# Second layer of a graph network's messages: three half-precision matmuls replaced by one 32-bit matmul

## What was changed

The gates keep their high and low halves. For the messages the two half-precision tiles are replaced by one 32-bit tile, hid_msg. ScalarE writes the ReLU of bank 1 to it, VectorE that of bank 2, each alone. In layer 2 each head and tile is one matmul of 32-bit operands, with the unsplit weights w2t. A new semaphore counts ScalarE's writes.

```diff
-        hid_hi = sb("hid_hi", [P, 2, PAIRS, 2, GROUP], F16)
+        hid_hi = sb("hid_hi", [P, 2, 2, GROUP], F16)
+        hid_msg = sb("hid_msg", [P, 2, PAIRS - 1, 2, GROUP], F32)
...
-        hid_lo = sb("hid_lo", [P, 2, PAIRS, 2, GROUP], F16)
+        hid_lo = sb("hid_lo", [P, 2, 2, GROUP], F16)
...
+            def relu_messages(g, s):
+
+                act.wait_ge(s_l1, g * PAIRS + 2)
+                act.activation(hid_msg[:, s, 0, :, :], ps_a[1][:, :, :], ACT.Relu).then_inc(s_msg, 1)
...
                 if more:
-                    relu(g + 1, 1 - s, 0)
+                    relu_gates(g + 1, 1 - s)
                 if not (fixed(g) and g < 1):
                     exponentials(g - 1, 1 - s)
                 if more:
-                    relu(g + 1, 1 - s, 1)
-                    relu(g + 1, 1 - s, 2)
+                    relu_messages(g + 1, 1 - s)
...
+            def relu_messages(g, s):
+
+                dve.wait_ge(s_l1, g * PAIRS + 3)
+                dve.tensor_scalar(hid_msg[:, s, 1, :, :].rearrange("p a g -> p (a g)"), ps_a_flat[2], 0.0, None,
+                                  ALU.max).then_inc(s_hid, 1)
...
                 if more:
-                    relu_low(g + 1, 1 - s, 0)
+                    relu_low(g + 1, 1 - s)
                 if begun:
                     weights(g - 1, 1 - s, (u - 1) % SLOTS)
                 if more:
-                    relu_low(g + 1, 1 - s, 1)
-                    relu_low(g + 1, 1 - s, 2)
+                    relu_messages(g + 1, 1 - s)
...
                     if not (fixed(g) and g < 1):
-                        pe.wait_ge(s_hid, g * PAIRS + (c - PAIRS + 1))
+                        if c == 1:
+                            pe.wait_ge(s_msg, g)
+                        else:
+                            pe.wait_ge(s_hid, 2 * g - (1 if c == 0 else 0))
...
                 for h in range(HEADS):
-                    if h % 2 == 0:
-                        pe.wait_ge(s_hid, g * PAIRS + (h // 2 + 2))
+                    if h == 0:
+                        pe.wait_ge(s_msg, g + 1)
+                    if h == 2:
+                        pe.wait_ge(s_hid, 2 * g + 2)
                     for t in range(TILES):
                         cols = slice(t * P, (t + 1) * P)
-                        last = split(ps_b[:, t, h * D:(h + 1) * D], hid_hi[:, s, 1 + h // 2, h % 2, cols],
-                                     hid_lo[:, s, 1 + h // 2, h % 2, cols], (w2_hi, w2_lo), h * D, (h + 1) * D,
-                                     stop=(h == HEADS - 1))
+                        last = pe.matmul(ps_b[:, t, h * D:(h + 1) * D], hid_msg[:, s, h // 2, h % 2, cols],
+                                         w2t[:, h * D:(h + 1) * D], start=False, stop=(h == HEADS - 1),
+                                         skip_group_check=True)
                 last.then_inc(s_l2, 1)
```

More of the change, by code:

```diff
@@ L177, in gnn_preln_kernel @@
         sign_out = [place_t[:, :, :].rearrange("p b t -> p (b t)"),
-                    hid_lo[:, :, :, :, :].rearrange("p s c a g -> p (s c a g)").bitcast(BF16)[:, 0:T]]
+                    hid_msg[:, :, :, :, :].rearrange("p s c a g -> p (s c a g)").bitcast(BF16)[:, 0:T]]
         inv = key[0][:, 0:3 * BLOCKS * HEADS].rearrange("p (k b h) -> p k b h", b=BLOCKS, h=HEADS)
@@ L238, in gnn_preln_kernel @@
         s_hids = sem("s_hids")
+        s_msg = sem("s_msg")
         s_scaled = sem("s_scaled")
@@ L458, in _, with relu_gates @@
                 turned(n, k)
-            def relu(g, s, c):
-                act.wait_ge(s_l1, g * PAIRS + c + 1)
-                act.activation(hid_hi[:, s, c, :, :], ps_a[c][:, :, :], ACT.Relu).then_inc(s_hids, 1)
+            def relu_gates(g, s):
+                act.wait_ge(s_l1, g * PAIRS + 1)
+                act.activation(hid_hi[:, s, :, :], ps_a[0][:, :, :], ACT.Relu).then_inc(s_hids, 1)
+            def relu_messages(g, s):
+                act.wait_ge(s_l1, g * PAIRS + 2)
+                act.activation(hid_msg[:, s, 0, :, :], ps_a[1][:, :, :], ACT.Relu).then_inc(s_msg, 1)
             def copy_feat(g, s):
@@ L509, in _ @@
             copy_feat(1, 1)
-            for c in range(PAIRS):
-                relu(0, 0, c)
+            relu_gates(0, 0)
+            relu_messages(0, 0)
             for g in HEAD:
@@ L778, in compare, with relu_low @@
                                   ALU.is_equal).then_inc(s_pick, 1)
[L780 to L784, removed]
+            def relu_low(g, s):
+                dve.wait_ge(s_hids, g + 1)
+                dve.scalar_tensor_tensor(hid_lo[:, s, :, :].rearrange("p a g -> p (a g)"), ps_a_flat[0], 0.0,
+                                         hid_hi[:, s, :, :].rearrange("p a g -> p (a g)"),
                                          ALU.max, ALU.subtract).then_inc(s_hid, 1)
+            def relu_messages(g, s):
+                dve.wait_ge(s_l1, g * PAIRS + 3)
+                dve.tensor_scalar(hid_msg[:, s, 1, :, :].rearrange("p a g -> p (a g)"), ps_a_flat[2], 0.0, None,
+                                  ALU.max).then_inc(s_hid, 1)
             def add_up(g, blk):
@@ L852, in step @@
                 if more:
-                    relu_low(g + 1, 1 - s, 1)
-                    relu_low(g + 1, 1 - s, 2)
+                    relu_messages(g + 1, 1 - s)
             for g in range(3):
                 compare(g, 0, g)
-            for c in range(PAIRS):
-                relu_low(0, 0, c)
+            relu_low(0, 0)
+            relu_messages(0, 0)
             for g in HEAD:
@@ L995, in layer2 @@
                                   skip_group_check=True)
-                pe.wait_ge(s_hid, g * PAIRS + 1)
+                pe.wait_ge(s_hid, 2 * g + 1)
                 for t in range(TILES):
@@ L999, in layer2 @@
                     for k in range(2):
-                        split(ps_b[:, t, VALS:VALS + HEADS], hid_hi[:, s, 0, k, cols], hid_lo[:, s, 0, k, cols],
+                        split(ps_b[:, t, VALS:VALS + HEADS], hid_hi[:, s, k, cols], hid_lo[:, s, k, cols],
                               (w2_hi, w2_lo), VALS + k * HEADS, VALS + (k + 1) * HEADS)
                 for h in range(HEADS):
-                    if h % 2 == 0:
-                        pe.wait_ge(s_hid, g * PAIRS + (h // 2 + 2))
+                    if h == 0:
+                        pe.wait_ge(s_msg, g + 1)
+                    if h == 2:
+                        pe.wait_ge(s_hid, 2 * g + 2)
                     for t in range(TILES):
                         cols = slice(t * P, (t + 1) * P)
-                        last = split(ps_b[:, t, h * D:(h + 1) * D], hid_hi[:, s, 1 + h // 2, h % 2, cols],
-                                     hid_lo[:, s, 1 + h // 2, h % 2, cols], (w2_hi, w2_lo), h * D, (h + 1) * D,
-                                     stop=(h == HEADS - 1))
+                        last = pe.matmul(ps_b[:, t, h * D:(h + 1) * D], hid_msg[:, s, h // 2, h % 2, cols],
+                                         w2t[:, h * D:(h + 1) * D], start=False, stop=(h == HEADS - 1),
+                                         skip_group_check=True)
                 last.then_inc(s_l2, 1)
```

## What the kernel has to compute

```python
def _lrelu(v):
    return jnp.where(v >= 0, v, NEG_SLOPE * v)
row, col = (edge_index[0], edge_index[1])
e = jnp.concatenate([x[row], x[col]], axis=-1)
g1 = _lrelu(jnp.einsum('ef,hgf->heg', e, gate_w1))
alpha = _lrelu(jnp.einsum('heg,hog->heo', g1, gate_w2))
w_edge = pos[col][None, :, None]
a = w_edge * jnp.exp(alpha)
seg = lambda t: jax.ops.segment_sum(t, row, num_segments=N_NODES)
rowsum = jax.vmap(seg)(a)
inv = 1.0 / rowsum + 1e-16
alpha_n = a * inv[:, row]
m1 = _lrelu(jnp.einsum('ef,hgf->heg', e, msg_w1))
beta = _lrelu(jnp.einsum('heg,hog->heo', m1, msg_w2))
out_h = jax.vmap(seg)(alpha_n * beta)
return jnp.mean(out_h, axis=0)
```

## The kernel as it stood

| | before |
|---|---|
| time, median of 3 (lowest to highest) | 4249.82 us (4244.15 to 4250.25) |
| the profiled execution's own time | 4244.12 us |
| its span | 4242.3 us |
| TensorE matmuls busy | 3776.2 us, 89%, 56,072 records |
| TensorE weight loads busy | 3476.0 us, 82% |
| VectorE busy | 3916.2 us, 92% |
| ScalarE busy | 3532.3 us, 83% |
| GpSimd busy | 2779.5 us, 66% |
| chain that ended last, by engine | TensorE 88%, VectorE 8%, ScalarE 2% |

### One profiled run, no edit

One profiled execution on the slowest core, in us unless ns is written; L12 is line 12 of the kernel. 1 busy time (PEld: TensorE's weight loads), 2 busy tenths in 40 slices (PEclk: granted clock), 3 DMA queues, 4 the chain that ended last, 5 costly groups with the idle time before them and its releaser, 6 DMA issues.

```text
span 4242.3 us, 171969 instructions
## 1 busy us (share of the span) xinstructions
PE 3776.2 (89%) x56072; PEld 3476.0 (82%) x56072; DVE 3916.2 (92%) x8079; ACT 3532.3 (83%) x7682; POOL 2779.5 (66%) x3344
## 2 busy tenths in 40 slices
PE   0221499999999999999999999999999999999995
PEld 0111399999999999999999999999999999999995
DVE  8788799999999999999999999999999999999998
ACT  7111399999999999999999999999999999999994
POOL 0100277777777777777777777777777777777773
PEclk9855699999999999999999999999999999999997
DMA  1300122222222222222222222222222222222232
GB/s 36 37 0 0 24 38 37 37 37 37 37 37 37 37 37 37 37 37 37 37 37 37 37 37 37 37 37 37 37 37 37 37 37 37 37 37 37 37 37 28
DMA packets 324383, 147.39 MB, mean 35 GB/s; under 512 B 187705, under 2 KB 297474, under 8 KB 324354
## 3 DMA queue, kind: packets, MB, share of 16 engines
q0 software_dynamic: 53248, 55.48, 11.8%
q1 hardware_dynamic: 270786, 91.55, 10.2%
q10 hardware_dynamic: 320, 0.00, 0.0%
HBM read 140.92 MB, written 5.33 MB: 34 GB/s over the span
## 4 chain that ended last, share of the span: by engine, by line
PE 88%; DVE 8%; ACT 2%; SPq 1%; issue 1%; POOL 0%; DMA 0%; POOLq 0%; DVEq 0%; ACTq 0%
PE ps_b L994 13%; PE ps_a L975 13%; PE ps_a L976 13%; PE ps_a L977 13%; PE ps_b L985 7%; PE ps_b L984 7%; PE ps_b L983 7%; PE ps_s L1019 6%; PE ps_s L1020 5%; DVE key L593 3%; DVE key L594 3%; PE ps_x L962 2%; PE ps_x L964 2%; PE ps_a L949 1%; ACT hid_lo L446 1%; ACT place_t L446 1%
## 5 line engine op out<-in xcount | busy, mean ns | idle before, releaser
L399 POOL DMA_INDIRECT rows<-node_d,idx x1664 | 1721.1, 1034 | 399.0 <-issue 298.0
L783 DVE SCALAR_TENSOR_TENSOR hid_lo<-ps_a,hid_hi 128x512 f16<-128x512 f32 x2496 | 1630.9, 684 | 28.5 <-ACT hid_hi L463 21.3
L463 ACT ACTIVATE hid_hi<-ps_a 128x512 f16<-128x512 f32 x2496 | 1391.3, 594 | 21.8 <-PE ps_a L977 1.4
L975 PE MATMUL ps_a<-feat,w_src 128*128 128x256 f16 x4992 | 1361.6, 273 | 1.3 <-DVE hid_lo L783 1.3
L976 PE MATMUL ps_a<-feat,w_dst 128*128 128x256 f16 x4992 | 1361.6, 273 | 0.0
L977 PE MATMUL ps_a<-feat,w_lo 128*128 128x256 f16 x4992 | 1361.6, 273 | 0.0
L406 POOL TENSOR_TENSOR vals<-beta,vals 128x512 f32<-128x512 f32 x832 | 870.2, 1046 | 541.8 <-DVE vals L801 534.7
L985 PE MATMUL ps_b<-w_hi,hid_lo 128*128 128x64 f16 (+1 forms) x9984 | 924.9, 183 | 0.0
L984 PE MATMUL ps_b<-w_lo,hid_hi 128*128 128x64 f16 (+1 forms) x9984 | 921.5, 183 | 0.0
L983 PE MATMUL ps_b<-w_hi,hid_hi 128*128 128x64 f16 (+1 forms) x9984 | 920.8, 183 | 0.0
L983 PEld LDWEIGHTS ps_b<-w_hi,hid_hi 128*128 128x128 f16 x9984 | 854.4, 97 | 10.8
(11 more groups left out here) (167 smaller groups left out, 6411.7 us busy)
## 6 DMA issues: line engine op xcount, KB each, us to landing
place_bc<-place_d SPq DMA_DIRECT2D x832, 64.0 KB
hblk<-hsrc_d SPq DMA_DIRECT2D x832, 32.0 KB
rows<-node_d,idx POOLq DMA_INDIRECT x1664, 3.4
node_d<-node SPq DMA_DIRECT2D x1, 1625.0 KB, 21.4
hsrc_d<-node SPq DMA_DIRECT2D x2, 800.0 KB, 21.0
out_dram<-xc SPq DMA_DIRECT2D x1, 1536.0 KB
splace<-in_src_dram SPq DMA_DIRECT2D x1, 768.0 KB
sdst<-in_dst_dram SPq DMA_DIRECT2D x1, 768.0 KB
```

The costliest lines, as they stand in the source:

```text
L399: pool.indirect_dma_start(out=rows[:, u, t, :], out_offset=None, in_=node_d, in_offset=bass.IndirectOffsetOnAxis(ap=idx[:, u, t:t + 1], ax ...
L463: act.activation(hid_hi[:, s, c, :, :], ps_a[c][:, :, :], ACT.Relu).then_inc(s_hids, 1)
L783: dve.scalar_tensor_tensor(hid_lo[:, s, c, :, :].rearrange("p a g -> p (a g)"), ps_a_flat[c], 0.0, hid_hi[:, s, c, :, :].rearrange("p a g ...
L975: pe.matmul(o, w1_src[:, 2 * c + k, :], feat[:, f, 0, :], start=True, stop=False)
```

## Expected

The prediction took TensorE to bound the loop: 1.81 us of 32-bit records against 0.69 removed, +1.12 us per group, +930 us over 832 groups on 4,250 us. It predicted 5,180 us, 8 times in 10 between 5,040 and 5,350.

## Measured

The kernel now needs 21.2% more time.

The changed kernel takes 5148.45 us (median of 4, 5146.76 to 5149.81) beside 4250.03 us for the kernel before (median of 4): 1.2118 times as long, 95% interval 1.2097 to 1.2139, or +898.4 us. The kernel before was run again beside the experiments and took 4243.45 us there (median of 7); the ratios given with the experiments are to those runs and are taken over all executions, so they differ in the fourth digit from the ratio of the medians.

What follows compares the result with a forecast made beforehand.

Steps and rivals of the forecast that it cites:

- TensorE sets the time in the loop: Loop over the 832 groups: TensorE is busy 100.00 us of 100, VectorE 94.06 and ScalarE 92.42.
- each 32-bit message matmul is two records with a load each: Message layer 2: 8 matmuls of 32-bit operands per group make 16 records, each matmul being two records with own weight load.
- The price of a record: Message matmuls in the loop: 0.113 us per 32-bit record, paced by its weight load; 16 records are 1.81 us per group.
- The second: Steady loop: two 32-bit weight loads start 0.12 us apart at granted clock 1.00, used to price a record.
- the first reading: Line 917: eight 32-bit records 0.22 us apart though only 64 columns streamed; taken as low pace despite reading 1.00.
- The sum: Per group on TensorE: 1.81 us added against 0.69 removed, +1.12 us, or +930 us over 832 groups.
- the lost passes of VectorE and ScalarE bring nothing: In the loop VectorE loses a 0.68 us pass, ScalarE one of 0.59; both had slack, so no time is saved.
- waits on them would vanish: In the loop, waits on VectorE and ScalarE should vanish once each has lost a pass; no size given.
- The way to a faster kernel: Message matmuls: 32-bit loads hide under preceding matmuls, 16 x 0.028 us, -0.24 us per group, 4,050 us; chance of faster 0.03.
- The worse case: Message matmuls: line 917's pace is that of the full clock, 16 x 0.22 us per group, 6,600 us; no separate chance.

## Review

### Why the prediction came out as it did

The main cause of the measured +898 us is the load of 32-bit stationary operands on TensorE, which has no idle time in the loop. The change replaces, in each of 832 groups, 24 half-precision records that start 0.028 us apart with 16 32-bit records that start 0.111 us apart: 1.76 us where there were 0.66. Three runs show that it is the load. With twice the columns streamed through each 32-bit message matmul the kernel took the same time (5145.39 us against 5148.45). With half the stationary columns the records started 0.058 us apart and the kernel took 4628.42 us (one run). With the rounded 32-bit type (fp32r), which needs one record per matmul instead of two, each record took 0.111 us still and the kernel 4403.68 us (one run). A fourth run settles the side question: with the removed passes of ScalarE and VectorE put back it took 5147.08 us.

Point by point:

- That TensorE sets the time in the loop was right: it was busy 100 of 100 us before and is so after.
- That each 32-bit message matmul is two records with a load each was right: 13,312 records are 16 per group. The Trainium skill, page "FP8 and Floating Point Precision", section "TensorE Precision Notes", gives four passes for true 32-bit products; the trace shows two records for each matmul, and no run here counts the passes within a record.
- The price of a record, 0.113 us, was 0.002 us too high: it is 0.111. It was set between two readings: half of the 0.22 us between 32-bit records before the loop, taken to run at the low pace, and the 0.12 us between two 32-bit loads of the segment sum in the loop. The second did not show a load's price: matmuls of 262 columns run between those loads, and half-precision loads with 256 columns between them also start 0.11 us apart. That the load and not the stream sets the 0.22 us had its ground in the first reading, where 64 and 128 streamed columns went at the same pace; the four columns that follow there do so too (0.22 us a record). The Trainium skill, page "TensorE: Matmul & The Clock Gate", section "LDWEIGHTS", gives columns / 1.2 ns, which for 128 columns is 107 ns, and in the section on weight-path modes it says that the fast load is not used for 32-bit operands. The 0.111 us agree with both; the half-precision loads of the gates start 0.025 us apart, less than a quarter of the 107 ns.
- The sum was +1.12 us per group and +930 us; measured are +1.08 to 1.10 us and +898 us. The mis-sized term is the record's price: 16 x 0.002 x 832 = 27 us of the 32 us between the predicted 5,180 and the measured 5148.45.
- That the lost passes of VectorE and ScalarE bring nothing was right: putting them back changed nothing. That run has the two engines at 76 and 72 of 100 us; for the kernel before, with 94 and 92, it rests on the trace, in which no wait of TensorE hung on them. That waits on them would vanish missed what happened: TensorE had none, and the waits of the other engines grew, ScalarE's for the last message matmul from 5.8 to 35.3 us in 100.
- The way to a faster kernel, a 32-bit load hidden under the matmul before it at 0.028 us a record, did not happen: the loads do run beside the matmuls, but one starts only every 0.111 us, and that sets TensorE's pace.
- The worse case, 0.22 us a record as in the 32-bit matmuls before the loop, did not happen either. Taking that stretch to be at the low pace was right, against its reading of 1.00: the very same form of matmul (128 stationary columns, 64 streamed, two records) started 0.22 us apart there and 0.111 us apart in the loop.

### What to carry to other kernels

Before a split of a 32-bit product into half-precision parts is taken back, count weight loads, not products. Here, with 64 columns streamed, a record cost its load, and one 32-bit load of 128 columns (0.111 us) was worth four half-precision records (0.028 us each), so 16 of them lost to 24. A longer stream makes better use of a 32-bit load: in this loop 128 columns went for the price of 64. And before work is taken from a busy engine, look whether the engine at 100% ever waits for it: here it did not, and putting the passes back into the changed kernel left the time as it was (5147.08 us against 5148.45).

### What was unexpected of the hardware

- A reading of 1.00 for the granted clock is not always one. In the kernel before, the stretch at 93 to 97 us reads 1.00, and yet its 32-bit records start (1.97 - 0.42) / 7 = 0.22 us apart, twice the 0.111 us of the same form in the loop at 1.00. Every stretch of the first 160 us reads 1.00, even that from 85 to 93 us, in which TensorE does nothing. Twelve 32-bit transposes at 168.37 us take the same 2.82 us in a stretch read as 0.91 (160 to 180 us) as at 270.18 us in one read as 0.53 (260 to 330 us). So the reading says nothing of the clock at the start of this trace. The records there go at half the pace of the loop, as they would at the lower of the two levels (1.2 and 2.4 GHz); the level itself is not shown.

```profile
85.00:93.00 8.00, 0.00 (x0) 0.00 (x0) 7.90 (x7) 8.00 (x11) 0.00 (x0) 1.00 0.00 0
...
160.00:180.00 20.00, 5.92 (x26) 5.12 (x26) 16.17 (x29) 3.92 (x8) 0.00 (x0) 0.91 0.00 0
...
168.37 2.82 PE L949 MATMUL ps_a<-ident,key 128*128 128x128 f32 x12 [12.88 <-DVE key L594]
```

- A change of the array's shape may have a price: with half the stationary columns, the stretch of 64-column loads between stretches of 128-column ones had an added gap of 0.07 us going in and 0.15 us coming out, together a quarter of what the narrower loads saved in each group (16 x 0.053 = 0.85 us).
- The rounded 32-bit type (fp32r), with one record per matmul, loads no faster than the full one: 0.111 us a record in both.
